# A fused attention and token-selected transformer layer: plain rows at one half tile a unit, unit transfers on another queue, and the last output block in other PSUM banks

### Which function is being tuned?

```python
xn = layernorm(x)                                  # x: [4, 4096, 1024] f32
s  = attn(xn)      # layernorm, low-rank q/k/v (512), rope, 16 heads of 64, softmax over 4096 keys,
                   # out @ w_out.T + residual
f  = ffn_block(xn) # a router picks 511 of the 4096 tokens of a batch entry; only these go through an
                   # attention of their own, then gelu(rmsnorm(x1) @ w1) @ w2;
                   # every other row of f is the plain row xn
return x + s * silu(f)
```

### What does the change do?

- Plain rows: 32 half tiles were made two a unit in units 0 to 15 (at steps 15 and 26, stored at 22 and 31). Now one a unit in units 0 to 27 (at step 16, stored from step 20), with a second one (at 27, stored at 31) in units 10, 12, 14 and 16; the three VectorE operations of one follow in consecutive steps.
- The store of a unit's output (`o_scr`) and the loads of the next weights are issued by SyncE (the store at step 14) instead of ScalarE (step 20).
- The constants with the epsilons (`small`) get a semaphore of their own, are loaded first, and ScalarE starts on these alone.
- Output products: the gate tiles `sgt` get four buffers instead of two; the last of the four blocks is summed in eight PSUM banks (score, turn and output banks) with seven of the eight products ahead of the last quotient. In the last units a block comes due at step 8 instead of 12, and the quotient runs in steps 5 to 10.
- The selected-token block: mask transposes take two slots of three and are spread over more steps, and the sine tables get more steps.

```diff
-        if kc == (20 if u == NU - NQB + 1 else 12) and u > 0:
+        if kc == (20 if u == NU - NQB + 1 else 8 if u > NU - NQB + 1 else 12) and u > 0:
...
-BASE_AT = (15, 26)
-BASE_OUT = (22, 31)
-QUOT_AT = (5, 6, 8, 9, 11, 12)
+BASE_AT = (16, 27)
+BASE_OUT = (20, 31)
+BASE_TWO = (10, 12, 14, 16)
...
-NCONST = 4
+NCONST = 3
...
+def quot_at(u):
+    return (5, 6, 7, 8, 9, 10) if u > NU - NQB else (5, 6, 8, 9, 11, 12)
+
+def base_of(u, h):
+    if u >= NU - NQB or (h and u not in BASE_TWO):
+        return None
+    return u + sum(t < u for t in BASE_TWO) + h
+
+def bases_by(u):
+    return sum(base_of(v, h) is not None for v in range(u + 1) for h in range(2))
...
-    sgt = [ff(32 + 4 * j, D) for j in range(2)]
-    at = [ff(40 + 4 * j, D) for j in range(4)]
+    sgt = [ff(32 + 4 * j, D) for j in range(4)]
+    at = [ff(48 + 4 * j, D) for j in range(4)]
+    last_banks = [PS[:, 512 * k:512 * k + 512] for k in range(4)] + gb + [PA, PB]
...
+        def last_outp(o):
+            def part(j):
+                if j == 4:
+                    e.wait_ge(sem["v_turn"], t.k)
+                if j == 6:
+                    e.wait_ge(sem["a_fl"], NU)
+                for pr in range(NP - 1):
+                    e.matmul(last_banks[j], o[:, pr, (j // 2) * 128:(j // 2) * 128 + 128], wo[:, pr, (j % 2) * 512:(j % 2) * 512 + 512], start=(pr == 0), stop=False)
+
+            def whole(j):
+                e.matmul(last_banks[j], o_buf(NU - 1)[:, (j // 2) * 128:(j // 2) * 128 + 128], wo[:, NP - 1, (j % 2) * 512:(j % 2) * 512 + 512],
+                         start=False, stop=True).then_inc(sem["p_fin"], 1)
+
+            for j in range(4):
+                part(j)
+            e.wait_ge(sem["v_ot"], NU)
+            for j in range(4):
+                whole(j)
+            for j in range(4, 8):
+                part(j)
+                whole(j)
+            yield
...
         def mask_rows():
             n = masks[0]
-            if n == 32:
+            slots[0] += 1
+            if n == 32 or slots[0] % 3 == 0:
                 return
...
+        e.dma_start(out=small, in_=cst["c_small"]).then_inc(sem["dSM"], 16)
         e.dma_start(out=rwb, in_=rw_in.partition_broadcast(128)).then_inc(sem["dRW"], 16)
-        for dst, src in ((small, cst["c_small"]), (idbf, cst["c_idbf"]), (g2c, g2_in), (b2c, b2_in)):
+        for dst, src in ((idbf, cst["c_idbf"]), (g2c, g2_in), (b2c, b2_in)):
             e.dma_start(out=dst, in_=src).then_inc(sem["dC"], 16)
         e.dma_start(out=rbc, in_=rb_in.partition_broadcast(128)).then_inc(sem["dRB"], 16)
-        e.wait_ge(sem["dC"], 16 * NCONST)
+        e.wait_ge(sem["dSM"], 16)
...
-            if kc in BASE_AT and 2 * u < BASES:
-                j = 2 * u + BASE_AT.index(kc)
+            if kc in BASE_AT and base_of(u, BASE_AT.index(kc)) is not None:
+                j = base_of(u, BASE_AT.index(kc))
...
-            if kc == 20 and 0 < u <= NU - NQB:
-                e.wait_ge(sem["v_ot"], u)
-                pp, qq = unit(u - 1)
-                e.dma_start(out=o_scr[pp, :, qq * 512:(qq + 1) * 512], in_=ots).then_inc(sem[f"dO{(u - 1) % 2}"], 16)
...
     def sync_prog(e):
...
-            for j, k0 in ((2 * u, BASE_OUT[0]), (2 * u + 1, BASE_OUT[1])):
-                if kc == k0 and 0 <= j < BASES:
+            p, qb = unit(u)
+            if kc == 14 and 0 < u <= NU - NQB:
+                e.wait_ge(sem["v_ot"], u)
+                pp, qq = unit(u - 1)
+                e.dma_start(out=o_scr[pp, :, qq * 512:(qq + 1) * 512], in_=ots).then_inc(sem[f"dO{(u - 1) % 2}"], 16)
...
+            for j, k0 in ((base_of(u, 0), BASE_OUT[0]), (base_of(u, 1), BASE_OUT[1])):
+                if kc == k0 and j is not None:
                     sync_base_out(e, j)
                     if j + 1 < BASES:
                         e.wait_ge(sem["dBS"], 32 * (j + 1))
                         sync_base_in(e, j + 1)
```

More of the change, by code:

```diff
@@ L207 @@
     "a_bh a_bt a_c a_ex a_fex a_fl a_h a_ht a_own a_r a_r1 a_rm a_sin a_th a_un a_zt dA0 dA1 dA2 dA3 dBS dBX "
-    "dC dL1 dL2 dMA0 dMA1 dMK dMT0 dMT1 dMT2 dO0 dO1 dOT0 dOT1 dPB dPC dPS dPW dRB dRW dSG0 dSG1 dST dSTW dTB dUA "
+    "dC dL1 dL2 dMA0 dMA1 dMK dMT0 dMT1 dMT2 dO0 dO1 dOT0 dOT1 dPB dPC dPS dPW dRB dRW dSG0 dSG1 dSG2 dSG3 dSM dST dSTW dTB dUA "
     "dUB dUK0 dUK1 dW10 dW11 dW12 dW13 dW20 dW21 dWD dWQ dCL dWO dWS0 dWS1 dX0 dX1 dX2 dX3 dX4 "
-    "dX5 dXB dXS0 dXS1 dY0 dY1 dY2 dY3 dZS dZX0 dZX1 dZX2 dZX3 g_nb g_own g_vt p_al p_av p_c p_oh p_sc p_tp p_turn "
+    "dX5 dXB dXS0 dXS1 dY0 dY1 dY2 dY3 dZS dZX0 dZX1 dZX2 dZX3 g_nb g_own g_vt p_al p_av p_c p_fin p_oh p_sc p_tp p_turn "
     "p_vb v_b v_b2 v_bs v_dig v_fo v_fr v_g v_gw v_hn v_idx v_mt v_mv v_nh v_oh v_ot v_own v_pr "
     "v_rm v_rope v_sc v_st v_tab v_tk v_turn v_u v_vb v_w v_wa v_y v_z ").split()
+def quot_at(u):
[6 more added lines that the diff above has]
+    return sum(base_of(v, h) is not None for v in range(u + 1) for h in range(2))
 def build_program():
@@ L470, in outp @@
             e.wait_ge(sem[f"dOT{qb % 2}"], 16 * (qb // 2 + 1))
+            if qb == NQB - 1:
+                e.wait_ge(sem["a_ex"], NS)
+                yield from last_outp(ot[qb % 2])
+                return
             e.wait_ge(sem["v_ot"], NU - NQB + qb + 1)
@@ L559, in ffn @@
                 yield True
-            for _ in range(POS_STEPS + 6):
+            for _ in range(POS_STEPS + 10):
                 yield None
@@ L824, in vector_prog @@
         masks = [0]
+        slots = [0]
         def turn():
@@ L905, in quotient @@
                 e.wait_ge(sem["a_fl"], u + 1)
-                e.wait_ge(sem["v_b"], min(BASES, 2 * u + 2))
+                e.wait_ge(sem["v_b"], bases_by(u))
                 e.transpose(den[64:128, :], osa[64:128, :]).then_inc(*c.up(sem["v_own"]))
@@ L947, in outp @@
                 n = qb * 4 + cc
-                sg, a = sgt[n % 2], at[n % 4]
+                sg, a = sgt[n % 4], at[n % 4]
                 for hb in range(2):
-                    yield
-                    yield
                     h = slice(hb * 512, hb * 512 + 512)
-                    b = turn()
+                    last = qb == NQB - 1
+                    if last:
+                        b = last_banks[2 * cc + hb]
+                        e.wait_ge(sem["p_fin"], 2 * cc + hb + 1)
+                    else:
+                        yield
+                        yield
+                        b = turn()
                     if hb == 0:
-                        e.wait_ge(sem[f"dSG{n % 2}"], 16 * (n // 2 + 1))
+                        e.wait_ge(sem[f"dSG{n % 4}"], 16 * (n // 4 + 1))
                         e.wait_ge(sem[f"dA{n % 4}"], 16 * (n // 4 + 1))
-                    e.tensor_tensor(sg[:, h], b, sg[:, h], ALU.mult).then_inc(*t.up(sem["v_turn"]))
-                    e.wait_ge(sem["v_turn"], t.k)
+                    m = e.tensor_tensor(sg[:, h], b, sg[:, h], ALU.mult)
+                    if last:
+                        m.then_inc(*c.up(sem["v_own"]))
+                        own()
+                    else:
+                        m.then_inc(*t.up(sem["v_turn"]))
+                        e.wait_ge(sem["v_turn"], t.k)
                     e.tensor_tensor(a[:, h], sg[:, h], a[:, h], ALU.add).then_inc(sem["v_y"], 1)
@@ L1122, in ffn @@
                 e.tensor_copy(tz, tw).then_inc(*c.up(sem["v_own"]))
+                mask_rows()
+                yield None
                 own()
@@ L1154, in ffn @@
             for n in range(MASK_STEPS):
-                if n < 8:
-                    mask_rows()
+                mask_rows()
                 yield None
@@ L1381, in vector_prog @@
                 e.tensor_copy(statt[:, :, 3], r13).then_inc(*c.up(sem["v_own"]))
-            if it in (6, 9):
+            if it in (7, 9):
                 row = it // 9
@@ L1402, in vector_prog @@
             u, kc = divmod(i, NKC)
-            if u and kc in QUOT_AT:
-                quotient(u - 1, QUOT_AT.index(kc))
+            if u and kc in quot_at(u - 1):
+                quotient(u - 1, quot_at(u - 1).index(kc))
             for h in range(2):
-                if 2 * u + h < BASES and kc - BASE_AT[h] in (1, 3, 5):
-                    base(2 * u + h, (kc - BASE_AT[h]) // 2)
+                if base_of(u, h) is not None and 1 <= kc - BASE_AT[h] <= 3:
+                    base(base_of(u, h), kc - BASE_AT[h] - 1)
             side.step(i)
-        for k in range(len(QUOT_AT)):
+        for k in range(6):
             quotient(NU - 1, k)
@@ L1463, in ffn @@
             for j, to in ((0, fsin), (1, fcos)):
-                yield None
+                for _ in range(4):
+                    yield None
                 e.wait_ge(sem["v_sc"], j + 1)
                 e.activation(to, tw, AF.Sin).then_inc(sem["a_sin"], 1)
-                yield None
                 yield None
@@ L1652, in sync_prog @@
             u, kc = divmod(i, NKC)
-            for j, k0 in ((2 * u, BASE_OUT[0]), (2 * u + 1, BASE_OUT[1])):
```

(23 more changed lines are left out.)

### What does the profiler show before the change?

How to read it: one execution, slowest core, us unless ns; L and a number is a source line. 1 busy time by engine, 2 the same in 40 slices (tenths; PEclk the granted TensorE clock), 3 DMA queues, 4 the chain that set the end, 5 groups by cost and what they waited for, 6 DMA issues and landing times.

```text
span 1633.7 us, 30839 instructions; the slowest of 8 cores (1605.7 to 1633.7 us)
## 1 busy us (share of the span) xinstructions
PE 1327.3 (81%) x9600; PEld 556.3 (34%) x9719; DVE 979.8 (60%) x1930; ACT 1260.7 (77%) x1414; POOL 136.3 (8%) x167
## 2 busy tenths in 40 slices
PE   2898877976658777887479889899999899978996
PEld 1454323322223322432124334433343334323332
DVE  5688677657543577576475565565744666373434
ACT  4788777876547977987389888888888788899781
POOL 1111000022112000000000010010101000021000
PEclk9899988998978999998799999999999999999998
DMA  8643611174777222121621261352526333036566
GB/s 248 172 127 85 91 40 40 48 110 122 169 189 162 56 49 53 43 53 39 98 53 43 70 106 27 56 56 30 72 24 81 31 53 33 4 107 186 174 187 216
DMA packets 145563, 147.09 MB, mean 90 GB/s; under 512 B 74449, under 2 KB 114385, under 8 KB 144992
## 3 DMA queue, kind: packets, MB, share of 16 engines
q0 software_dynamic: 75584, 49.11, 21.7%
q1 hardware_dynamic: 55136, 87.31, 17.4%
q10 hardware_dynamic: 14688, 8.70, 1.9%
HBM read 136.77 MB, written 46.79 MB: 112 GB/s over the span
## 4 chain that ended last, share of the span: by engine, by line
PE 45%; ACT 17%; DVE 12%; issue 12%; DMA 9%; SPq 2%; ACTq 1%; DVEq 1%; another core or an unknown queue 0%; POOL 0%; POOLq 0%
ACT pt L1603 14%; PE PS L793 10%; PE PB L815 7%; PE PA L815 6%; DMA bx<-x 3%; PE PG L683 3%; DMA a_scr<-bx 3%; PE PG L449 3%; PE PG L668 3%; PE PG L477 2%; PE PG L428 2%; PE PS L732 2%; SPq L1666 2%; PE PG L586 1%; DVE r_q L842 1%
## 5 line engine op out<-in xcount | busy, mean ns | idle before, releaser
L1603 ACT ACTIVATE pt<-PS 128x1024 bf16<-128x1024 f32 x1024 | 1016.1, 1028 | 188.1 <-PE PS L793 160.7
L815 PE MATMUL PA<-pt,vt 64*128 64x512 bf16 x2048 | 547.1, 389 | 13.1 <-ACT osb L1436 5.9
L815 PE MATMUL PB<-pt,vt 64*128 64x512 bf16 x2048 | 548.0, 389 | 0.2 <-PE PB L815 0.2
L793 PE MATMUL PS<-qt,kt 64*128 64x512 bf16 x2048 | 411.6, 393 | 166.1 <-ACT pt L1603 160.7
L793 PEld LDWEIGHTS PS<-qt,kt 64*128 64x128 bf16 x2048 | 110.1, 95 | 432.0 <-issue 380.0
L815 PEld LDWEIGHTS PA<-pt,vt 64*128 64x128 bf16 x2048 | 192.2, 96 | 113.0 <-issue 34.1
L815 PEld LDWEIGHTS PB<-pt,vt 64*128 64x128 bf16 x2048 | 191.0, 97 | 87.6 <-issue 10.5
L842 DVE CAST r_q<-PG 128x512 bf16<-128x512 f32 x96 | 65.8, 685 | 91.2 <-PE PG L428 79.8
L1615 ACT ACTIVATE den<-bx,nmh,r1h 128x512 f32<-128x512 f32 x32 | 26.1, 815 | 86.3 <-DMA bx<-x 77.1
L886 DVE CAST vt<-PG 128x512 bf16<-128x512 f32 x64 | 44.0, 688 | 55.1 <-PE PG L449 52.5
L449 PE MATMUL PG<-wv,ckv 128*128 128x128 bf16 x1024 | 74.7, 226 | 0.0
(11 more groups left out here) (248 smaller groups left out, 1634.0 us busy)
## 6 DMA issues: line engine op xcount, KB each, us to landing
FA<-x SPq DMA_DIRECT2D x32, 512.0 KB, 3.9
bx<-x SPq DMA_DIRECT2D x32, 256.0 KB, 2.8
sg_scr<-bs SPq DMA_DIRECT2D x32, 256.0 KB
a_scr<-bx SPq DMA_DIRECT2D x32, 256.0 KB
mt_scr<-FA SPq DMA_DIRECT2D x32, 256.0 KB
FA<-fw POOLq DMA_DIRECT2D x32, 256.0 KB, 5.4
FA<-fw POOLq DMA_DIRECT2D x8, 1024.0 KB, 11.4
FA<-sg_scr SPq DMA_DIRECT2D x16, 512.0 KB, 6.4
```

Source lines behind the costliest of these rows:

```text
L793: m = e.matmul(sb_[:, h * 512:(h + 1) * 512], kt[64 * h:64 * h + 64, p % 2, kc * 128:(kc + 1) * 128], qt[64 * h:64 * h + 64, p % 2, qb * 5 ...
L815: m = e.matmul(PB if h else PA, vt[r, p % 2, k, 64 * h:64 * h + 128], pt[r, k % RING, h * 512:(h + 1) * 512], start=(k + cross == 0), stop ...
L1603: e.activation(pt[:, i % RING, :], s_bank(i), AF.Exp, scale=0.125).then_inc(sem["a_ex"], 1)
```

### How long did it take before?

| what | us |
|---|---|
| median of 3 runs | 1637.75 (1630.62 to 1640.93) |
| the profiled execution: time, span of the slowest core | 1635.28, 1633.7 |
| spans of the eight cores | 1605.7 to 1633.7 |
| TensorE (PE) busy | 1327.3 (81%) |
| ScalarE (ACT) busy | 1260.7 (77%) |
| VectorE (DVE) busy | 979.8 (60%) |
| GpSimd (POOL) busy | 136.3 (8%) |
| of the exponentials (L1603, 1024 of them) busy | 1016.1 |
| shares of the chain that ended last | PE 45%, ACT 17%, DVE 12%, issue 12%, DMA 9% |

### What happened to the run time?

The edit saved 5.7% of the run time.

| | before | changed kernel |
|---|---|---|
| time | 1635.06 us | 1541.46 us |
| ratio | | 0.9427 (95% interval 0.9384 to 0.9469), 5.7% or about 94 us less |
| profiled execution: time, span of the slowest core | 1635.28, 1633.7 us | 1538.75, 1537.2 us |

The account below looks back on a forecast made before the run. The prediction took the plain-row stage to be bounded by stalls, ScalarE and TensorE waiting for half-tile loads through the single buffer bx. It summed 1637.75 - 70 + 6 - 11 - 4 - 5 to about 1554 us, range 1522 to 1597.

Parts of the forecast that it names:

- The stage is bounded by stalls: Plain-row stage, 305 to 943 us: stalls, not an engine, set the time; TensorE busy 74% and ScalarE 76%.
- one half a unit by itself makes even the longest wait disappear: Plain rows: with one half tile a unit a load has some 35 us, so even the 22.6 us wait disappears.
- the rows' term: Plain-row stage: 70 us gained by making one half tile a unit, four units keeping two.
- 94.6 us of waits, 70 gained: Plain-row stage: ScalarE's waits of 77.1 us for bx, 9.2 for the quotient, 8.3 before the sines; 70 us gained.
- 6 us charged for the later units: Twelve later units, TensorE nearly full: one more half tile each, charged at 6 us.
- The start, 4 us for ScalarE's first tile: Kernel start: ScalarE waits 16.3 us for a constant, TensorE still needs the last; only about 4 us comes off.
- The end, 11 us from early loads and products summed ahead: After the last quotient, 27 us: early row loads and seven eighths of products summed leave about 16, 11 gained.
- The transfers off ScalarE, 5 us: ScalarE's queue: taking the output store and weight loads off it gives 5 us.
- The other side, SyncE held up by quotients and waits moved to later units, 1660 us: SyncE waits for quotients before row transfers, later half tiles collide with feed-forward work, waits move; near 1660 us; slower 0.03.

### Why the prediction held, and which step of it did not

The prediction said 1554 us (1522 to 1597), faster with 0.91: the kernel takes 1541.46 us, 5.7% less than before. The main cause is what it named, idle time of engines that wait for transfers in units 0 to 15, and not less work: TensorE and ScalarE are busy 1326.4 and 1257.9 us as before (1327.3 and 1260.7), ScalarE's wait for the half tile in `bx` went from 77.1 us to none, and units 1 to 15 became 82.3 us shorter. Two parts of the change did this: the new placing of the half tiles (58 us when it is the only change) and the wider spacing of the selected-token block's work (about 21 us lost when it alone is put back).

- **The stage is bounded by stalls: right.** With two half tiles in each unit as before but 31 of the 32 loads of `bx` left out, and so with all of the work, the kernel took 3.7% less than before. With the two halves merely placed further apart it took some 28 us less.

- **That one half a unit by itself makes even the longest wait disappear: wrong, and this is the step that failed.** The prediction gave the rows 70 us, less 6 charged later, and gave the spacing of the selected-token block (mask transposes in two slots of three instead of every one, more steps for the sines) no time at all. The size of the rows' term is not what failed: with the placing alone the kernel took 3.5% less, 58 us (48 to 68 by the interval), where the sum had 64. But with all of the change except the placing it took 4.1% less (67 us), and with both 5.7% (94 us). So about 31 us can be had from either part, each of these numbers being uncertain by 7 to 10 us, and the rest of the change adds 36 us to the rows, for which the sum had 20. The two longest waits, 16.03 and 22.56 us, half of the 77.1, were not mainly a matter of the placing. They lie in units 5 and 12, which together became 11.2 us shorter with the placing alone and 48.7 us with the rest alone; in the other units of 1 to 15 it was the placing that gave the time, 47.8 us alone (all in one profiled execution of each):
  - In unit 5 (394 to 474 us before) a second stall stood behind the wait. VectorE's mask transposes waited 14.6 us for the stores that free their buffers and the gathers that fill them. With the rows alone ScalarE's wait for `bx` went, VectorE's grew to 20.3 us, and the unit still took 72.6 us instead of 79.0. With all of the change but the placing it took 55.0, with the whole change 54.6.
  - In unit 12 the half tile's transfers met GpSimd's 2 MB copy of `wo_b`. With the rows alone the store of the half tile was issued 0.06 us before that copy, took 16 us, and ScalarE waited 16.2 us in this unit, which keeps two halves. With the wider spacing of the selected-token block the copy is issued 7.5 us after the load that this unit needs. It then delays the next store of the row tile by as much, 17 us to its landing, but nothing waits for that one.
  - With the spacing put back into the changed kernel both stalls returned (unit 5: 69.2 us, unit 12: 66.2) and it took about 21 us more.

  The sum came out near, 84 us forecast and 94 measured, partly by luck: the spacing that it left out is worth about 21 us, and against that stand an end that it put too high (below) and a term for the rows that is somewhat above what they gave alone, though within its interval.

- **94.6 us of waits, 70 gained: near in size, but not for the reason given.** It counted ScalarE's waits for the quotient (9.2 us) and ahead of the sines (8.3 us) with the 77.1. These stayed, at 7.6 and 7.3 us; the 77.1 went in full, part of it by the spacing.

- **6 us charged for the later units: right for the rows, hidden in the sum.** Units 16 to 27, which take on twelve more half tiles, took 501.6 us with the placing alone (494.9 before), and 494.8 with the whole change against 485.9 with all of it but the placing: 7 to 9 us. In total they stayed as they were, since the rest of the change gave the 9 us back; how it did so was not looked into.

- **The start, 4 us for ScalarE's first tile: right.** TensorE's first transposes start at 16.34 us instead of 20.20. The exponentials start at 166.58 us instead of 172.72; the head with unit 0 gained 10.5 us, the rest of it in unit 0, which makes one half tile instead of two.

- **The end, 11 us from early loads and products summed ahead: right where it was looked for, but mostly paid for before.** From the last copy of `osa` to the end it is 21.2 us instead of 33.4, and the two loads of 7.34 and 6.84 us are out of the chain. But units 28 to 31 take 162.4 us instead of 153.9: eight output products of the third block that ran after the last unit now run before its end, and early in this stretch TensorE waits 4.7 us for the first `o_scr` load, which lands 14.61 us after its issue. The last four units and the end together gain 3.7 us. No run takes this part of the change alone.

- **The transfers off ScalarE, 5 us: neither confirmed nor refuted.** With them put back the kernel took about 4 us more, and the two intervals overlap.

- **The other side, SyncE held up by quotients and waits moved to later units, 1660 us: did not come about.** After the change no wait for `bx` is left anywhere, though SyncE waits for quotients ahead of the row transfers.

That transfers of different queues get in each other's way is shown by the load of `bx` that GpSimd's copy delayed in the kernel before: it landed after 21.9 us, where the median of the 32 is 2.8. The Trainium skill, "DMA: Bandwidth & Descriptors", section "Issuing engines are not separate DMA queues", says that transfers begun by any engine run on the same 16 DMA engines and interleave, and that issuing from several engines saves only issue time. The trace agrees with the first by these 21.9 us. The second is not tested closely: the move of issues from ScalarE to SyncE is worth about 4 us, with intervals that overlap.

The clock moved with the stalls, but it is a small part of the gain. The granted clock was 0.91 from 305 to 943 us before, 0.81 in unit 5 and 0.82 in unit 12; over the same steps after it is 0.95, and 0.84 and 1.00 in the two units. TensorE's busy time over these steps is 470.65 us before (3485 matmuls in the trace) and 468.78 us after (3524), so the work itself became only some 2 to 7 us shorter. That is an estimate from the two windows, the larger figure for equal counts; TensorE's idle time in the windows fell from 167 to 97 us.

### What carries over to other kernels?

A wait in a profile says what ended last, not what the time would be without it: before pricing its removal, look for what else was waiting in the same stretch on the other engines, here the mask transposes behind the wait for `bx`. When two waits cover each other, removing one gives little: in that unit the wait of 16.03 us went and the unit became 6.4 us shorter, while with the burst of mask stores spread out, and the rows placed as before, it became 24.0 us shorter. And where a long wait for a small transfer is a single one among many short ones, look for the large transfer that ran beside it. A few steps can be enough: with the 2 MB copy 7.5 us after the load instead of 8.6 us ahead of it, the unit took 41.3 us instead of 66.2.

### What did the runs show of the hardware?

- A 256 KB load that otherwise lands in 2.8 us took 21.9 us beside a 2 MB copy from GpSimd that was issued 5.5 us ahead of it (778.19 and 783.71 us) and itself took 27.1 us. Two weight loads of 256 KB that GpSimd issued just ahead of the copy landed after 6.2 and 9.9 us, so they are not what held the load to the end. In all four kernels in which ScalarE had a long wait for this load (the one before, the halves placed further apart, the placing alone, the spacing put back), its half tile started 0.5 to 0.8 us after the copy had landed. How the DMA engines take turns is not shown.
- The stores of mask tiles were slow to issue: the 32 of them, 256 KB each, took 0.32 to 4.91 us of SyncE's queue for an issue in the kernel before, median 1.20, where a store of the row tile of the same size took 0.43 in the median. Sixteen of them held the queue for 35.06 us (waits between them included), and a store of the row tile stood behind them.
